# A recommender tower on one core: first transfers ordered by need, dummy matmuls on zeros, one fold moved, and a last layer in four column groups

## The chip, the core and the metric

The kernel runs on one core of a Trainium2 chip. The metric is the device time of one execution in microseconds (us), the median of three runs. Engines are named TensorE (PE in the profile, its weight loads PEld), VectorE (DVE), ScalarE (ACT), GpSimd (POOL) and SyncE (SP, which only issues transfers here).

## What is computed

For 1024 samples, 32 embedding tables of 64 numbers are looked up; every pair of the 32 fields is combined through its own 64x64 matrix, and the 496 results and 16 dense features go through a small network. All is float32.

```python
e = jnp.stack([tbl_0[ids[:, 0]], ..., tbl_31[ids[:, 31]]], axis=1)   # 1024 x 32 x 64
p, q = e[:, ids_x, :], e[:, ids_y, :]                                # the 496 pairs x < y
z = einsum('bpj,bpj->bp', einsum('bpi,pij->bpj', p, w), q)           # 1024 x 496
h = concatenate([z, dense_ctx], axis=1)                              # 1024 x 512
h = maximum(h @ W_top1 + b_top1, 0)
h = maximum(h @ W_top2 + b_top2, 0)                                  # 1024 x 256
y = h @ W_top3                                                       # 1024 x 1
```

## The kernel before

**Stages and steps.** The batch is cut into five stages of 128, 128, 256, 256 and 256 samples (`STAGES`). A stage has 31 steps. A step multiplies one tile of 4x128 weight columns (256 KB, fetched for each step of each stage into a ring of eight, `W_RING`) with the transposed embeddings `xs`, into PSUM (`products_of_unit`, L608). A step is one unit of two PSUM banks in the stages of 128 samples and two units in those of 256; three such buffers (`PS_BUFS`) stand between TensorE and VectorE. VectorE multiplies each unit with the partner fields (`multiply_unit`, L506 and L520) into a ring `prod`, which holds nine steps of 256 samples. TensorE sums over the partitions by matmuls with a window of ones, into four column groups of 32 (`sum_step`, L639), the result collecting in one bank, `zacc`, from which ScalarE copies a block every eight steps (L442) and VectorE the last one (L535).

**Order.** Everything is written out by hand. `BUNDLES` says after which step which couples of fields are transposed (L590) from the gathered rows, `SUMS_AT` after which step the sums have come how far, as (step, sums done). A product step that was folded, that is, whose two halves were added beforehand, needs one round of 8 matmul records for its sum instead of two. `FOLDS_AT` puts such folds on VectorE (L529) after a given step, `POOL_FOLDED` puts folds of the last stage on GpSimd (L376), which does them after its last gather. In the last stage VectorE folds step 12, after step 13. Each matmul in float32 shows as two records in the profile.

**Rows and tables.** GpSimd issues 252 indirect gathers (L369), one for 128 rows of one field, in the order of the bundles: four for bundle 0, four for bundle 1, and so on. Bundle 2 isn't gathered: its four tables of 250 KB are loaded whole by ScalarE's queue, VectorE makes one-hots from the ids (L479) and TensorE looks the rows up (L581). After a bundle is transposed ScalarE copies it out of PSUM (`xs`, L398) and makes the partner copies (`quarters`, `special`, L408 to L428).

**Start.** SyncE's queue issues in order: the first ids, the identity matrix, weights 0, `numbers`, the ids for the look-up (256 KB), the two windows of ones, the rest of the ids, then weights 1 to 7 without a wait. The identity and the two windows share one semaphore, `consts_loaded`. Ahead of bundles 0, 2, 4 and 5 TensorE does 4, 4, 4 and 2 dummy matmuls of the identity with itself (`CLOCK_KEPT`, `keep_clock`, L566), once all three constants are there. Bundle 0 comes ahead of step 0, bundles 1, 2 and 3 in this order ahead of step 2, bundle 4 ahead of step 5 and bundle 5 ahead of step 9.

**The network.** The first half of the batch goes through it within stage 3 (the fourth), one group of matmuls at each step of `MLP_AT`; the second half after the last step, its first layer in parts around the last sums. The third layer is two matmuls into one partition of the bank `tps`:

```python
for kb in range(H2 // P):
    done = nc.tensor.matmul(bank[0:1, :], wt3[:, kb:kb + 1], h2s[:, kb, :], ...)
```

ScalarE copies 1x512 numbers out of PSUM (in the profile of the tail L454), and SyncE stores them.

## Time and profile before

| what | value |
|---|---|
| runs before | 428.17, 428.72, 428.96 us (median 428.72) |
| profiled execution | 429.1 us, its span 427.2 us |
| TensorE busy | 404.8 us, 95% of the span, 4770 matmul records |
| VectorE busy | 336.9 us, 79% |
| GpSimd busy | 305.7 us, 72% |
| ScalarE busy | 184.3 us, 43% |
| mean granted clock of TensorE | 0.992 |
| transfers | 53.29 MB, mean 125 GB/s |

The page of the profile groups instructions by line; the timeline lists them in order of time, equal neighbours merged, with the idle time of the engine before the first of them in brackets and what ended it. Times count from the first instruction of the span. A granted clock of 1.00 is 2.4 GHz, 0.50 is 1.2 GHz.

### The profile page before, as it was taken

The page shows a single profiled execution, that of the slowest core. Times are in us where ns is not written, and L with a number is a line of the kernel's source. Part 1 is how long each engine was busy: PE and PEld are TensorE (multiplying, and loading weights), DVE is VectorE, ACT ScalarE, POOL GpSimd, SP SyncE. Part 2 cuts the span into 40 slices and gives each one's busy share as a digit, 9 for nine tenths or more (in the row PEclk, how much of TensorE's full clock was granted, in tenths as well). Part 3 has the DMA queues.
Part 4 walks back from the last instruction along what each step waited for, and adds up shares of the span by engine and source line. Part 5 has one row for each costly group of instructions (what it writes and reads, how often), then busy time and mean ns, then how long its engine had stood idle before and what let it go on. Part 6 is the DMA issues. An engine that isn't in the chain of part 4 may idle for free.

```text
span 427.2 us, 11522 instructions
## 1 busy us (share of the span) xinstructions
PE 404.8 (95%) x4770; PEld 294.6 (69%) x4770; DVE 336.9 (79%) x371; ACT 184.3 (43%) x506; POOL 305.7 (72%) x281
## 2 busy tenths in 40 slices
PE   0889998999999999999999999999999998999997
PEld 0779998898887677677765656557657676667542
DVE  0349778589988889999998899857999989899400
ACT  1287566391655465225761146405648361000021
POOL 5877777777777777777777777777778965859400
PEclk9999999999999999999999999999999999999999
DMA  6847767476747444544343344333443432320000
GB/s 159 246 126 214 233 181 225 123 229 199 197 132 259 139 102 127 146 121 110 106 125 97 82 117 122 104 75 81 123 120 97 120 81 93 100 75 2 2 0 0
DMA packets 32830, 53.29 MB, mean 125 GB/s; under 512 B 7638, under 2 KB 7894, under 8 KB 32652
## 3 DMA queue, kind: packets, MB, share of 16 engines
q1 hardware_dynamic: 24196, 43.27, 33.0%
q0 software_dynamic: 8064, 8.27, 9.9%
q10 hardware_dynamic: 520, 1.02, 0.8%
q8 instruction: 38, 0.62, 0.6%
q14 instruction: 12, 0.10, 0.1%
HBM read 52.54 MB, written 0.00 MB: 123 GB/s over the span
## 4 chain that ended last, share of the span: by engine, by line
PE 78%; ACT 7%; DVE 6%; issue 5%; DMA 2%; POOL 1%; DVEq 0%
PE pbuf L608 45%; PE zacc L639 17%; ACT quarters L436 4%; PE tps L590 4%; DVE prod L506 4%; PE pbuf L646 3%; PE tps L646 3%; DVE prod L529 2%; DMA rows<-tbl_d,idx 2%; PE tps L652 2%; PE pbuf L652 2%; ACT xs L398 1%; PE tps L658 1%; PE tps L581 1%; POOL rows L369 1%
## 5 line engine op out<-in xcount | busy, mean ns | idle before, releaser
L369 POOL DMA_INDIRECT rows<-tbl_d,idx x252 | 246.6, 979 | 78.8 <-issue 75.9
L506 DVE TENSOR_TENSOR prod<-pbuf,quarters 128x1024 f32<-128x1024 f32 x224 | 259.3, 1216 | 46.2 <-PE pbuf L608 32.0
L608 PE MATMUL pbuf<-xs,weights 64*128 64x256 f32 (+1 forms) x2480 | 246.0, 347 | 5.1 <-DVE prod L506 4.0
L608 PEld LDWEIGHTS pbuf<-xs,weights 64*128 64x128 f32 x2480 | 199.5, 190 | 48.7 <-issue 28.7
L639 PE MATMUL zacc<-prod,window 128*32 128x256 f32 (+1 forms) x1968 | 92.2, 333 | 2.1 <-ACT zs L442 1.8
L436 ACT ACTIVATE quarters<-tps 32x256 f32<-32x256 f32 (+1 forms) x256 | 86.2, 337 | 2.7
L639 PEld LDWEIGHTS zacc<-prod,window 128*32 128x32 f32 x1968 | 55.4, 110 | 33.4 <-issue 7.9
L376 POOL TENSOR_TENSOR prod<-prod 128x1024 f32<-128x1024 f32 x25 | 58.8, 2382 | 15.3 <-DVE prod L506 15.2
L398 ACT ACTIVATE xs<-tps 128x512 f32<-128x512 f32 (+1 forms) x33 | 18.7, 566 | 89.1 <-PE tps L590 88.3
L529 DVE TENSOR_TENSOR prod<-prod 128x512 f32<-128x512 f32 (+1 forms) x78 | 45.8, 637 | 0.1
L442 ACT ACTIVATE zs<-zacc 128x256 f32<-128x256 f32 (+1 forms) x15 | 5.1, 342 | 80.9 <-PE zacc L639 80.8
L520 DVE TENSOR_TENSOR prod<-pbuf,special 128x512 f32<-128x512 f32 (+1 forms) x40 | 21.7, 574 | 0.3 <-PE pbuf L608 0.3
L590 PE MATMUL tps<-ident,rows 128*128 128x128 f32 x120 | 20.5, 292 | 0.5 <-DMA rows<-tbl_d,idx 0.5
L590 PEld LDWEIGHTS tps<-ident,rows 128*128 128x128 f32 x120 | 12.9, 143 | 9.7 <-issue 9.0
L566 PE MATMUL tps<-ident 128*128 128x128 f32 x24 | 4.8, 364 | 11.6 <-DMA window<-window_d 11.6
L646 PE MATMUL tps<-zs,wt 128*128 128x512 f32 x32 | 14.8, 604 | 0.0
L646 PE MATMUL pbuf<-zs,wt 128*128 128x512 f32 x32 | 14.2, 598 | 0.0
L520 DVE TENSOR_TENSOR prod<-pbuf,xs 128x512 f32<-128x512 f32 (+1 forms) x20 | 11.5, 574 | 1.5 <-PE pbuf L608 1.5
L479 DVE TENSOR_TENSOR prod<-wt,numbers 125x1024 f32<-125x1024 int32 x4 | 4.6, 1221 | 9.8 <-DMA wt<-small_ids_d 9.8
L566 PEld LDWEIGHTS tps<-ident 128*128 128x128 f32 x24 | 4.3, 266 | 11.7 <-issue 11.6
L535 DVE TENSOR_TENSOR zs<-zacc,dense 128x256 f32<-128x256 f32 (+1 forms) x5 | 1.8, 366 | 12.4 <-PE zacc L639 12.4
L646 PEld LDWEIGHTS pbuf<-zs,wt 128*128 128x128 f32 x32 | 5.9, 190 | 7.4 <-issue 7.4
(33 smaller groups left out, 119.3 us busy)
## 6 DMA issues: line engine op xcount, KB each, us to landing
weights<-wtiles_d SPq DMA_DIRECT2D x155, 256.0 KB
rows<-tbl_d,idx POOLq DMA_INDIRECT x252, 2.8
wt<-wtop_d SPq DMA_DIRECT2D x1, 1024.0 KB
zs<-tbl_d ACTq DMA_DIRECT2D x4, 250.0 KB
dense<-dense_d SPq DMA_DIRECT2D x1, 512.0 KB, 4.5
wt<-wtop_d SPq DMA_DIRECT2D x1, 512.0 KB
wt<-small_ids_d SPq DMA_DIRECT2D x1, 256.0 KB, 7.1
idx<-ids_d SPq DMA_DIRECT2D x1, 112.0 KB, 8.5
```

What stands on the lines that cost most here:

```text
L369: pool.indirect_dma_start(rows[:, c % ROWS_RING, f * EMBED:(f + 1) * EMBED], None, tables[2 * j + f], bass.IndirectOffsetOnAxis(ap=idx[:, ...
L376: nc.gpsimd.tensor_tensor(both[:, :, 0, :], both[:, :, 0, :], both[:, :, 1, :], ALU.add).then_inc(pool_folded, 1)
L398: nc.scalar.activation(xs[:, slot:slot + couples, 0:cols], of, ACT.Copy).then_inc(x_ready, 1)
L436: done = nc.scalar.activation(quarters[PART * n:PART * (n + 1), number % Q_RING, part, 0:cols], of[at:at + PART, n // 2 * cols:(n // 2 + 1 ...
L506: done = nc.vector.tensor_tensor(to, of, q, ALU.mult)
L520: done = nc.vector.tensor_tensor(to[:, :, h, :], of, q, ALU.mult)
L529: nc.vector.tensor_tensor(both[:, :, 0, :], both[:, :, 0, :], both[:, :, 1, :], ALU.add).then_inc(folded, 1)
L590: done = nc.tensor.transpose(tps[:, c * P:(c + 1) * P], rows[:, (start + c) % ROWS_RING, :], ident[:])
L608: done = nc.tensor.matmul(to[:, n, :], weights[a:a + EMBED, b % W_RING, duo * P:(duo + 1) * P], xs[a:a + EMBED, x_slot(s, i // 2), 0:cols] ...
L639: done = nc.tensor.matmul(zacc[32 * g:32 * (g + 1), 0:cols], ones_at, products_at(s, k, at, 1), start=(n == 0 and part == 0), stop=((n == ...
L646: done = nc.tensor.matmul(bank, wt1[:, kb, m * P:(m + 1) * P], zs[:, kb, h * COLS:(h + 1) * COLS], start=(kb == 0), stop=(kb == BLOCKS - 1))
L652: done = nc.tensor.matmul(bank, wt2[:, kb, m * P:(m + 1) * P], h1s[:, kb, :], start=(kb == 0), stop=(kb == H1 // P - 1))
```

## The change

- SyncE's queue: weights 1 come right after the look-up ids; then the queue waits for the second pair of tables (`tables_loaded[1]`), issues weights 2 to 4, waits for all four gathers of bundle 1 (`gathered[1]`), and issues the rest of the ids, the two windows and the further weights. ScalarE's queue issues the second pair of tables only when the gathers of bundle 0 have landed.
- The identity has a semaphore of its own; the windows have another, for which the first sum waits.
- Dummies: 24 ahead of bundle 0 and 4 ahead of bundle 1, none later, on a tile of zeros that VectorE sets at the start.
- In stages 2 and 3 one group of sums each is left out and its sums join the next group.
- The fold of step 12 of the last stage goes from VectorE to GpSimd, which has 26 folds then.
- The third layer becomes eight matmuls of 32 weight columns (of which one is used) on 128 samples each, in four column groups; the result is 128 samples on each of partitions 0, 32, 64 and 96, copied as 128x128 and stored as four rows.

```diff
-W_FIRST = 3
+W_FIRST = 5
...
     ((4, 3), (6, 6), (8, 8), (11, 11), (13, 13), (17, 15), (20, 16), (22, 18), (24, 21), (27, 24), (29, 27),
-     (30, 28), (32, 31)),
-    ((8, 8), (11, 9), (15, 12), (19, 16), (22, 19), (25, 21), (27, 24), (31, 29), (33, 30), (36, 31)),
+     (32, 31)),
+    ((8, 8), (11, 9), (15, 12), (19, 16), (25, 21), (27, 24), (31, 29), (33, 30), (36, 31)),
...
-    {13: (12,)},
+    {},
...
-    0, 1, 2, 3, 4, 5, 7, 8, 10, 11, 13, 14, 15, 16, 17, 18, 20, 21, 23, 24, 25, 26, 27, 28, 29
+    0, 1, 2, 3, 4, 5, 7, 8, 10, 11, 12, 13, 14, 15, 16, 17, 18, 20, 21, 23, 24, 25, 26, 27, 28, 29
...
-CLOCK_KEPT = (4, 0, 4, 0, 4, 2)
+CLOCK_KEPT = (24, 4, 0, 0, 0, 0)
...
-        wt3 = sb("wt3", [P, H2 // P])
+        wt3 = sb("wt3", [P, H2 // P, 32])
...
+        zeros = h2s[:, 0, 0:P]
...
-            return h1s[0:1, h, :]
+            return h1s[:, h, 0:P]
...
             sp.dma_start(some_ids[:, 0:COLS], small_ids.to_broadcast([P, COLS])).then_inc(some_ids_loaded, 16)
-            sp.dma_start(window[:], ones).then_inc(consts_loaded, 16)
-            sp.dma_start(window4[:], ones4).then_inc(consts_loaded, 16)
+            load_weights(1)
+
+            sp.wait_ge(tables_loaded[1], 16 * 2)
+            for b in range(2, W_FIRST):
+                load_weights(b)
+            sp.wait_ge(gathered[1], 16 * 4)
             sp.dma_start(idx[:, 2 * COUPLES:], ids[:, 2 * COUPLES:]).then_inc(ids_loaded, 16)
-            for b in range(1, W_FIRST):
-                load_weights(b)
+            sp.dma_start(window[:], ones).then_inc(windows_loaded, 16)
+            sp.dma_start(window4[:], ones4).then_inc(windows_loaded, 16)
...
-                sp.dma_start(out[:, h * COLS:(h + 1) * COLS], ys(h)).then_inc(y_stored, 16)
+                sp.dma_start(out[QUAD * h:QUAD * (h + 1), :], ys(h)[0:P:32, :]).then_inc(y_stored, 16)
...
+                else:
+                    act.wait_ge(gathered[0], 16 * 4)
...
-                    done = nc.scalar.activation(ys(h), bank[0:1, :], ACT.Copy)
+                    done = nc.scalar.activation(ys(h), bank[:, 0:P], ACT.Copy)
...
+            nc.vector.memset(zeros, 0.0).then_inc(zeroed, 1)
...
-                pe.wait_ge(consts_loaded, 3 * 16)
+                pe.wait_ge(zeroed, 1)
                 for n in range(matmuls):
-                    nc.tensor.matmul(bank[:, 0:P], ident[:], ident[:], start=True, stop=True)
+                    nc.tensor.matmul(bank[:, 0:P], zeros, zeros, start=True, stop=True)
...
-                pe.wait_ge(consts_loaded, 3 * 16)
+                pe.wait_ge(ident_loaded, 16)
...
+                    pe.wait_ge(windows_loaded, 2 * 16)
...
                 for kb in range(H2 // P):
-                    done = nc.tensor.matmul(bank[0:1, :], wt3[:, kb:kb + 1], h2s[:, kb, :],
-                                            start=(kb == 0), stop=(kb == H2 // P - 1))
+                    for g in range(QUAD):
+                        done = nc.tensor.matmul(bank[32 * g:32 * (g + 1), 0:P], wt3[:, kb, :],
+                                                h2s[:, kb, g * P:(g + 1) * P],
+                                                start=(kb == 0), stop=(kb == H2 // P - 1))
```

## Rows read from the trace of the kernel before

**Rows 1.** the costliest groups: line, engine, operation; busy us, mean ns; idle before, releaser
```profile
L369 POOL DMA_INDIRECT rows<-tbl_d,idx x252 | 246.6, 979 | 78.8 <-issue 75.9
```

**Rows 2.** timeline, start: begin us, us, engine, line, operation, [idle before it <- releaser]
```profile
6.61 0.95 POOL L369 DMA_INDIRECT rows<-tbl_d,idx  x1 [0.31 <-issue]
...
11.59 2.04 PE L566 MATMUL tps<-ident 128*128 128x128 f32 x8 [11.59 <-DMA window<-window_d]
...
12.15 1.97 POOL L369 DMA_INDIRECT rows<-tbl_d,idx  x1 [0.30 <-issue]
...
14.18 0.66 PE L590 MATMUL tps<-ident,rows 128*128 128x128 f32 x2 [0.54 <-DMA rows<-tbl_d,idx]
...
15.41 3.79 PE L608 MATMUL pbuf<-xs,weights 64*128 64x128 f32 x32 [0.56 <-ACT xs L398]
...
19.12 0.68 PE L590 MATMUL zacc<-ident,rows 128*128 128x128 f32 x2
...
20.63 3.71 PE L581 MATMUL tps<-prod,zs 125*64 125x128 f32 x64
...
24.64 2.06 PE L608 MATMUL pbuf<-xs,weights 64*128 64x128 f32 x32
...
28.35 1.16 PE L608 MATMUL pbuf<-xs,weights 64*128 64x128 f32 x16 [1.66 <-DVE prod L506]
...
75.20 3.26 PE L639 MATMUL zacc<-prod,window 128*32 128x128 f32 x112 [1.52 <-ACT zs L442]
```

**Rows 3.** the gathers' line: duration ns min/median/max, time to landing; all, 6:14, 150.5:161
```profile
L369 POOL DMA_INDIRECT rows<-tbl_d,idx x252: 941/947/1969, 2.7 to 324.9; - x126
...
DMA to landing us min/median/max: 6.2/6.7/7.4
...
DMA to landing us min/median/max: 2.4/3.0/3.6
```

**Rows 4.** timeline, a late bundle: its last gather, its transposes
```profile
159.73 0.95 POOL L369 DMA_INDIRECT rows<-tbl_d,idx  x1 [0.30 <-issue]
...
167.44 0.66 PE L590 MATMUL tps<-ident,rows 128*128 128x128 f32 x4
```

**Rows 5.** timeline of the last stage
```profile
325.96 18.64 POOL L376 TENSOR_TENSOR prod<-prod 128x1024 f32<-128x1024 f32 x8
...
336.22 1.50 PE L639 MATMUL zacc<-prod,window 128*32 128x256 f32 x24
...
343.82 2.80 PE L639 MATMUL zacc<-prod,window 128*32 128x256 f32 x48
...
354.78 3.44 DVE L529 TENSOR_TENSOR prod<-prod 128x512 f32<-128x512 f32 x2
...
359.41 4.70 PE L608 MATMUL pbuf<-xs,weights 64*128 64x256 f32 x24 [1.53 <-DVE prod L506]
...
366.81 11.40 DVE L506 TENSOR_TENSOR prod<-pbuf,quarters 128x1024 f32<-128x1024 f32 x10 [1.44 <-PE pbuf L608]
...
384.09 3.72 PE L608 MATMUL pbuf<-xs,weights 64*128 64x256 f32 x32
```

**Rows 6.** stretches: from:to, length, busy by engine, granted clock, DMA share, GB/s
```profile
30.00:31.00 1.00, 1.00 (x7) 1.00 (x6) 0.21 (x1) 0.95 (x4) 0.70 (x2) 0.50 0.44 61
...
361.00:364.00 3.00, 3.00 (x16) 2.29 (x12) 2.88 (x3) 0.00 (x0) 3.00 (x2) 0.50 0.34 93
...
364.00:365.00 1.00, 1.00 (x18) 0.56 (x20) 0.86 (x1) 0.00 (x0) 1.00 (x1) 0.79 0.00 0
```

**Rows 7.** timeline: sums on 128 columns, a copy, the tail
```profile
15.30 0.31 ACT L416 ACTIVATE special<-xs 64x128 f32<-64x128 f32 x1
...
103.78 0.65 PE L639 MATMUL zacc<-prod,window 128*32 128x128 f32 x16
...
423.09 1.88 PE L658 MATMUL tps<-h2s,wt 128*1 128x512 f32 x4 [0.78 <-ACT h2s L452]
...
425.01 0.59 ACT L454 ACTIVATE h1s<-tps 1x512 f32<-1x512 f32 x1 [1.97 <-PE tps L658]
```

More of the change, by code:

```diff
@@ L276, in build @@
         dense_loaded = sem("dense_loaded")
-        consts_loaded = sem("consts_loaded")
+        ident_loaded = sem("ident_loaded")
+        windows_loaded = sem("windows_loaded")
+        zeroed = sem("zeroed")
         mlp_loaded = sem("mlp_loaded")
@@ L327, in _ @@
             sp.dma_start(idx[:, 0:2 * COUPLES], ids[:, 0:2 * COUPLES]).then_inc(first_ids_loaded, 16)
-            sp.dma_start(ident[:], eye).then_inc(consts_loaded, 16)
+            sp.dma_start(ident[:], eye).then_inc(ident_loaded, 16)
             load_weights(0)
@@ L759 @@
         dense_rows[free[n]] = dense[:, n]
+    wt3 = np.zeros((P, H2 // P, 32), np.float32)
+    wt3[:, :, 0] = np.asarray(inputs["W_top3"]).reshape(H2 // P, P).T
     window = np.zeros((P, 62), np.float32)
@@ L778 @@
         "btop2_d": np.asarray(inputs["b_top2"]).reshape(H2 // P, P).T,
-        "wtop3_d": np.asarray(inputs["W_top3"]).reshape(H2 // P, P).T,
+        "wtop3_d": wt3,
         "dense_d": dense_rows,
@@ L791 @@
           for k, v in arrays.items()}
-    out = nc.dram_tensor("y_d", (1, BATCH), mb.dt.float32, kind="ExternalOutput").ap()
+    out = nc.dram_tensor("y_d", (CHUNKS, P), mb.dt.float32, kind="ExternalOutput").ap()
     build(nc, out, ap["ids_d"], [ap[f"tbl_{f}_d"] for f in ORDER], ap["wtiles_d"], ap["wtop1_d"],
```

## The prediction

> **What bounds the kernel now.** I read the page first. TensorE is busy for 95% of the 427.2 us span, as the table above says, and GpSimd spends 246.6 us in gathers plus 78.8 us between them, nearly all of it its own issue [rows 1]. So there are two streams: TensorE's, almost without holes, and that of the 252 gathers, which runs from 2.7 us without a wait until its folds begin at 325.96 us [rows 3, 5]. The gather stream is therefore a fixed clock: an earlier TensorE doesn't make it earlier. The profiled execution took 429.1 us, 1.9 us more than its span and 0.4 us more than the median of the runs, 428.72 us.
>
> Then the timeline of the first 32 us [rows 2]: TensorE's first useful work is the transposes at 14.18 us. They waited for the fourth gather, issued at 6.61 us; gathers issued there take 6.2 to 7.4 us to land, against 2.4 to 3.6 us later [rows 3], since the weights of eight steps and four tables are in flight. The two steps at 15.41 us take 3.79 us for 32 records, the same 32 take 2.06 us at 24.64 us: TensorE ran at half speed there, although the granted clock is given as full before 29 us. Last, the timeline of the last stage and of the tail [rows 5, 7], and the stretches by granted clock [rows 6]: a VectorE fold is followed by the longest late hole in TensorE's work, and that hole by a stretch at 0.50, the lower of the two levels, 1.2 GHz.
>
> **The start.** The fourth gather with 3.0 us to landing [rows 3] is there at 9.6 us. The 24 dummies are 48 records, from about 0.8 us, as they wait only for one small memset. A record took 2.04/8 = 0.255 us at half speed [rows 2], so 0.13 us at full speed. All cold they end at 0.8 + 12.2 = 13.0 us; if the speed rises 4 to 8 us after their begin (in the rows the engine is still slow at 19.2 us, 8 us after its first dummy, with holes between) they end at 9.0 to 11.0 us. So the first transposes move from 14.18 us to about 10 us. Their two steps then take 2.06 us, and the four dummies on bundle 1 fill a wait: its eighth gather is issued at 12.15 us (TensorE has nothing to do with that) and lands 3.0 us later, at 15.2 us, instead of being used at 19.12 us. The looked-up bundle (3.71 us) stands next in the queue, now without its four dummies. It ended at 24.34 us and will end at about 15.3 + 0.4 + 3.7 = 19.4 us, 4.9 us earlier. The copies of ScalarE, on which the step at 28.35 us hung, follow it. The dummies on two later bundles go too, and the half clock at 30 us [rows 6] may go; but that can't be cashed, because the gathers are due then.
>
> What is moved: weights 2 to 4 now wait in SP's queue for the second pair of tables, and behind them the rest of the ids, both windows and weights 5 to 7 for bundle 1's gathers, about 15 us. Step 2 starts at about 19.5 us, so weights issued at 13 us have 6 us; the ids are wanted at 39 us, the windows at the first sums (45 us). All of these are hidden; without cover a weight transfer would cost the some 3 us that one takes to land. ScalarE's two table issues behind bundle 0's gathers take 0.8 us, and the tables then have until 15.7 us. VectorE's one-hots stretch gathers (the one at 12.15 us takes 1.97 us against a median of 0.947 us) [rows 2, 3]; they come earlier now, which can delay the fourth gather by 0.5 us.
>
> How much of the 4.9 us lives on is decided by the gathers. The gather issued at 159.73 us has landed by 162.7 us, its transposes run at 167.44 us [rows 4]: room of 4.7 us. The tightest bundles have 4 to 5 us. I take 4.5 us after the start (bounds 2.5 and 5.5).
>
> **The middle.** The third layer of the first half of the batch sits in TensorE's queue: 4 records, 1.88 us, at 423.09 us in the tail and the same in the fourth stage [rows 7]. The new form is 16 records of 128x32 on 128 columns, exactly the 0.65 us of the sums at 103.78 us [rows 7]: 1.2 us less, twice. Two groups of sums fewer: 24 records take 1.50 us and 48 take 2.80 us [rows 5], so 8 cost 0.43 us and a group 0.2 us beyond; of that 0.14 us isn't overlapped, together 0.3 us. The sum of step 16 of the fourth stage now comes after step 25, and the ring of products holds nine such steps, so VectorE must hold its products of step 25 until then; about 1.4 us in which it was idle near there anyway. I cost it at nothing; uncovered it would be 1.4 us. TensorE comes to the last stage about 4.5 + 1.2 + 0.3 = 6.0 us ahead.
>
> **The last stage cashes only part of this.** GpSimd folds products there, and begins when its gathers are over. Eight folds take 18.64 us from 325.96 us [rows 5], 2.33 us each: the third is done at 332.95 us, the seventh at 342.27 us. The third sum starts at 336.22 + 0.87 = 337.1 us, so it can move by 4.1 us at most, and TensorE waits 1.9 us. In the next group, five sums (one of them double) stand from 343.82 us, and the last, which needs the seventh fold, starts at 345.98 us: it can move by 345.98 − 342.27 = 3.7 us. **So 3.7 us is what start and middle are worth together**, and this holds for any gain at the start above 2.2 us. Later folds, the added one included, are in time: at 2.33 us each fold 12 would be done at 351.6 us and fold 14 at about 357 us, while the sums of these steps, at 359.41 + 4.65 = 364.1 us now, would start at 364.1 − 3.7 − 1.5 − 1.7 = 357.2 us, the one of step 14 0.9 us after. Were the added fold not covered, it would cost up to 2.3 us.
>
> **The fold.** VectorE's two half folds of step 12 take 3.44 us at 354.78 us (one normally 0.68 us; GpSimd's fold runs beside them), and TensorE waits 1.53 us until 359.41 us [rows 5]. Without them VectorE waits for TensorE instead. This gives 1.53 us. Then the clock stands at 0.50 for 3 us and at 0.79 for one more [rows 6], which costs 3 x 0.50 + 0.21 = 1.7 us. TensorE had just been idle for 1.53 us, as it had been for 1.66 us before the earlier stretch at 0.50 [rows 2, 6]. I count it as given back (bounds 0 and 1.7). Against it: ten of VectorE's products take 11.40 us [rows 5], 1.14 us each, two to a step; TensorE needs 3.72/4 = 0.93 us for the same unit, and the hole and the slow stretch let VectorE catch up. With three buffers VectorE eats 0.2 us a unit of a lead of some 0.6 us (2.8 us for three of TensorE's units, less 0.93 us and 1.14 us and the handing over), and sums between give it back. Adding up steps 14 to 30, I get about 0.5 us of new waits (bounds 0 and 1.5).
>
> **The tail.** Third layer 1.88 − 0.65 = 1.24 us; the copy of 1x512 takes 0.59 us, one of 64x128 takes 0.31 us [rows 7], and 128 columns on all partitions should cost the same: 0.28 us. Four stored rows instead of one: nothing, at worst 0.3 us.
>
> In TensorEngine Tiling (Array Packing), section Key Properties, the Trainium skill says that a change of the tiling mode drains the engine, which speaks against putting a layer of 128x32 tiles behind full ones. In this trace a whole group of sums carries 0.2 us beyond its records, and in the tail TensorE is idle before the third layer anyway; by the rule the two layers would give 2.2 us in place of 2.5 us.
>
> Sum: 3.7 + 1.53 + 1.7 − 0.5 + 1.24 + 0.28 = 7.95, **8.0 us**. The profiled execution's 429.1 us becomes 421.1 us, the median 428.72 us becomes 420.7 us.
>
> **The rivals.**
> - *A new fall of the clock.* The wait of 1.9 us at the third sum is of the kind that stood before both falls. It costs 1.7 us, of which the later wait of 0.4 us takes back 0.4: total gain 6.7 us, 422.0 us. Against it: the hole of 1.52 us before 75.20 us [rows 2] brought none. Chance 0.2.
> - *The start gives less than 2.2 us*, for instance because zeros don't count as work for the clock. Then dummies end at 13.0 us, the first steps stay cold, and only 1.2 us is won: 1.2 + 1.5 = 2.7 in place of 3.7, total 7.0, 421.7 us; with nothing won at the start, 422.9 us. Chance 0.12. In the Trainium skill, page TensorE: Matmul & The Clock Gate, section What's actually happening, the clock is set by how busy the array has lately been; by that rule zeros count as any data do. No row here shows a matmul on zeros.
> - *VectorE becomes the bound of the last stage.* It needs 2.3 us a step, TensorE 1.9 us and the sums. It would eat the whole 1.7 us: 422.4 us. Against it: it had been idle 1.44 us at 366.8 us [rows 5], with TensorE at full speed again. Chance 0.08.
> - *More comes through*: the gathers end 1 us sooner, since fewer collide with VectorE's folds. 419.7 us or less. Chance 0.1.
> - *Slower than before.* The gather stream slips. Its mean is 979 ns against a median of 947 ns [rows 1, 3], 8 us in all, through gathers stretched while VectorE works from SBUF to SBUF. VectorE's folds now fall elsewhere between the gathers. The fixed clock and with it the kernel would slip one for one; it decides from 8.0 us, that is when this excess doubles. 76 folds against 252 gathers make that unlikely: 0.03, at 429.5 us or more.
>
> **How the numbers follow.** The forecast itself has 0.47: 420.7 us, own range 419.9 to 421.6 us. What is within 0.2% (0.9 us) this kernel's measurement can't tell from no change. The cases below 422.9 us and above 419.0 us hold more than 8 in 10, so I give 419.0 to 423.2 us. All cases but the last are faster by over 1%: faster 0.95, same 0.02 (a slip of 7 to 9 us, or nothing working), slower 0.03.
>
> **What would show it.** First transposes at 9.5 to 11 us, 32 records of the first steps in 2.1 us; the last gather again ending near 326 us; TensorE waiting for GpSimd's folds about 331 and 341 us; no 1.5 us hole after step 14, no clock at half near 360 us; the third layer 0.65 us, twice. Wrong it would be if the gathers end elsewhere than 325 to 327 us, if the clock falls again, or if VectorE holds TensorE back for more than 1.5 us in the last stage.

## The result, and the profile after

The changed kernel takes 422.86 us (median of 4 runs, 422.35 to 423.82), the one before, measured beside it, 428.83 us (4 runs). The ratio is 0.9872, 95% interval 0.985 to 0.9895: 5.5 us faster, by the interval 4.5 to 6.4, where 8.0 us was forecast. On the 428.72 us of the forecast the ratio makes 423.23 us, just beyond the 423.2 us at which the range given ends. The profiled executions differ by 6.75 us (429.1 and 422.35 us), the spans by 6.9 us.

The start of the changed kernel, from its timeline (columns as in [rows 2]):

```profile
1.15 8.48 PE L577 MATMUL tps<-h2s 128*128 128x128 f32 x48 [1.15 <-DVE h2s L548]
...
6.55 0.94 POOL L377 DMA_INDIRECT rows<-tbl_d,idx  x1 [0.30 <-issue]
...
8.93 4.63 DVE L489 TENSOR_TENSOR prod<-wt,numbers 125x1024 f32<-125x1024 int32 x4 [7.93 <-DMA wt<-small_ids_d]
9.05 1.92 POOL L377 DMA_INDIRECT rows<-tbl_d,idx  x1 [0.30 <-issue]
11.28 1.96 POOL L377 DMA_INDIRECT rows<-tbl_d,idx  x1 [0.30 <-issue]
...
11.62 0.41 PE L601 MATMUL tps<-ident,rows 128*128 128x128 f32 x2 [1.99 <-DMA rows<-tbl_d,idx]
12.20 1.28 ACT L408 ACT_TABLE_LOAD   x1 [12.20 <-DMA rows<-tbl_d,idx]
...
13.55 0.94 POOL L377 DMA_INDIRECT rows<-tbl_d,idx  x1 [0.30 <-issue]
...
14.02 3.67 PE L619 MATMUL pbuf<-xs,weights 64*128 64x128 f32 x32 [1.99 <-ACT xs L408]
...
18.61 0.38 PE L601 MATMUL zacc<-ident,rows 128*128 128x128 f32 x2
18.93 3.71 PE L592 MATMUL tps<-prod,zs 125*64 125x128 f32 x64
...
24.07 0.41 PE L601 MATMUL zacc<-ident,rows 128*128 128x128 f32 x2 [1.43 <-DMA rows<-tbl_d,idx]
```

The dummies end at 9.6 us, as expected, and the transposes are at full speed (0.41 us, 0.66 in [rows 2]). But the transposes run at 11.62, not 10; the two steps after them at 14.02, and again at half speed (3.67 us for 32 records, 2.06 us at full speed in [rows 2]). The eighth gather is issued at 13.55 us, 1.4 us later than before. The looked-up bundle ends at 22.6 us; it was to end at 19.4. The gathers issued between 9 and 14 us, in the line's view:

```profile
L377 POOL DMA_INDIRECT rows<-tbl_d,idx x3: 945/1923/1964, 9.1 to 13.5; - x3
...
DMA to landing us min/median/max: 3.4/4.6/5.0
```

4.6 us to land, not 3.0. Yet little else moves up to 14 us, as the windows from 10 to 18 us show (length, busy by engine, granted clock, DMA share, GB/s):

```profile
10.00:12.00 2.00, 0.38 (x2) 0.20 (x2) 2.00 (x3) 0.00 (x0) 1.70 (x2) 1.00 0.22 66
12.00:14.00 2.00, 0.03 (x1) 0.01 (x1) 1.56 (x2) 1.76 (x3) 1.70 (x2) 1.00 0.26 52
14.00:16.00 2.00, 1.98 (x18) 2.00 (x20) 0.00 (x0) 1.14 (x4) 1.43 (x2) 0.51 0.57 143
16.00:18.00 2.00, 2.00 (x21) 1.88 (x19) 0.00 (x0) 0.00 (x0) 1.65 (x2) 0.64 0.42 125
```

Fourth stage, last stage and tail of the changed kernel:

```profile
309.29 0.64 PE L672 MATMUL tps<-h2s,wt 128*32 128x128 f32 x16
...
311.69 1.13 PE L619 MATMUL pbuf<-xs,weights 64*128 64x256 f32 x8 [0.69 <-DVE prod L516]
...
325.63 0.94 POOL L377 DMA_INDIRECT rows<-tbl_d,idx  x1 [0.30 <-issue]
...
337.19 0.66 PE L601 MATMUL tps<-ident,rows 128*128 128x128 f32 x4
...
358.40 1.50 PE L651 MATMUL zacc<-prod,window 128*32 128x256 f32 x24
359.84 5.86 PE L619 MATMUL pbuf<-xs,weights 64*128 64x256 f32 x48
...
417.30 0.64 PE L672 MATMUL tps<-h2s,wt 128*32 128x128 f32 x16 [0.78 <-ACT h2s L462]
418.01 0.28 ACT L464 ACTIVATE h1s<-tps 128x128 f32<-128x128 f32 x1 [0.76 <-PE tps L672]
```

The third layer takes 0.64 us, but behind it TensorE waits 0.69 us for VectorE, where it had not waited (its last wait before the old layer was 0.21 us). The gathers end at 326.6 us. The hole of 1.53 us and the half-speed stretch of [rows 5, 6] are gone. TensorE's lead over the kernel before, read between the same work in both timelines:

| place | before, us | after, us | lead, us | forecast |
|---|---|---|---|---|
| bundle of [rows 4] | 167.44 | 165.25 | 2.2 | 4.5 |
| behind the third sum of the last stage | 339.58 | 337.19 | 2.4 | 3.7 (clipped from 6.0) |
| sums behind the removed hole | 364.04 | 358.40 | 5.6 | 6.9 |
| third layer, tail [rows 7] | 423.09 | 417.30 | 5.8 | 6.4 |
| end of the span | 427.2 | 420.3 | 6.9 | 8.0 |

In these two executions, then, the whole shortfall is at the start (2.2 for 4.5 us) and in the fourth stage (0.2 for 1.5 us), and the folds of GpSimd clip nothing.

A lead read from one pair of executions is uncertain by about a microsecond. Up to the bundle of [rows 4] the kernel before, the third layer alone and the fold alone (both below) are the same code, and they reach it at 167.44, 167.89 and 168.38 us.

### The profile page after: what moved, and what is told of

Its sections match the earlier page's. It is cut to its first block, busy times and chain, and to the rows that moved or that the text cites. A ratio compares the mean times of both kernels' runs of the same rounds, so it can differ in the third digit from the quotient of the medians.

```text
span 420.3 us, 11627 instructions
## 1 busy us (share of the span) xinstructions
PE 405.1 (96%) x4822; PEld 298.0 (71%) x4822; DVE 333.7 (79%) x370; ACT 183.4 (44%) x506; POOL 308.4 (73%) x282
## 3 DMA queue, kind: packets, MB, share of 16 engines
q0 software_dynamic: 8064, 8.27, 10.4%
## 4 chain that ended last, share of the span: by engine, by line
PE 81%; ACT 9%; issue 3%; DVE 3%; DMA 2%; POOL 1%; ACTq 0%; DVEq 0%
PE pbuf L619 48%; PE zacc L651 19%; ACT quarters L446 5%; PE tps L601 4%; PE pbuf L658 3%; PE tps L658 3%; DVE prod L516 2%; PE tps L664 2%; PE pbuf L664 2%; DVE prod L539 1%; DMA rows<-tbl_d,idx 1%; ACT xs L408 1%; POOL rows L377 1%; DMA idx<-ids_d 0%; ACT L408 0%
## 5 line engine op out<-in xcount | busy, mean ns | idle before, releaser
L384 POOL TENSOR_TENSOR prod<-prod 128x1024 f32<-128x1024 f32 x26 | 60.7, 2363 | 6.9 <-DVE prod L516 6.5
L539 DVE TENSOR_TENSOR prod<-prod 128x512 f32<-128x512 f32 (+1 forms) x76 | 42.4, 607 | 0.1
L601 PEld LDWEIGHTS tps<-ident,rows 128*128 128x128 f32 x120 | 12.5, 141 | 11.4 <-issue 10.7
L530 DVE TENSOR_TENSOR prod<-pbuf,xs 128x512 f32<-128x512 f32 (+1 forms) x20 | 11.4, 572 | 1.5 <-PE pbuf L619 1.5
L460 ACT ACTIVATE h1s<-pbuf,b 128x512 f32<-128x512 f32 x4 | 2.7, 687 | 18.9 <-PE pbuf L658 18.9
L658 PEld LDWEIGHTS tps<-zs,wt 128*128 128x128 f32 x32 | 5.8, 190 | 7.1 <-issue 7.1
```

Source lines behind the costliest of these rows:

```text
L384: nc.gpsimd.tensor_tensor(both[:, :, 0, :], both[:, :, 0, :], both[:, :, 1, :], ALU.add).then_inc(pool_folded, 1)
L530: done = nc.vector.tensor_tensor(to[:, :, h, :], of, q, ALU.mult)
L539: nc.vector.tensor_tensor(both[:, :, 0, :], both[:, :, 0, :], both[:, :, 1, :], ALU.add).then_inc(folded, 1)
L601: done = nc.tensor.transpose(tps[:, c * P:(c + 1) * P], rows[:, (start + c) % ROWS_RING, :], ident[:])
L658: done = nc.tensor.matmul(bank, wt1[:, kb, m * P:(m + 1) * P], zs[:, kb, h * COLS:(h + 1) * COLS], start=(kb == 0), stop=(kb == BLOCKS - 1))
```

## The experiments

**The parts by themselves.** Four kernels, each the kernel before with some of the parts. They were measured together, beside the kernel before (median of 26 runs 428.75 us).

Start alone:

```diff
-W_FIRST = 3
+W_FIRST = 5
...
-CLOCK_KEPT = (4, 0, 4, 0, 4, 2)
+CLOCK_KEPT = (24, 4, 0, 0, 0, 0)
...
+                    act.wait_ge(gathered[0], 16 * 4)
```

> The kernel before with the start of the change alone: staged transfers, 24 and 4 dummies on zeros. Theory 1: 2.2 us less than before, with the first steps again at half speed and the bundles 4 and 5 waiting for their gathers. Theory 2: about 0 us at the end, though TensorE is 2.2 us ahead at 100 us. My prediction's terms would give 3.7 us, cut by GpSimd's folds in the last stage.

Everything but the start (fold, two sums, third layer):

```diff
-     (30, 28), (32, 31)),
+     (32, 31)),
...
-    {13: (12,)},
+    {},
...
+                    for g in range(QUAD):
```

> The kernel before with all of the change but the start: the fold of step 12 to GpSimd, two groups of sums fewer, the third layer in four column groups; first transfers and dummies as before. Theory 1 (the parts add up, and the start is worth the 2.2 us by which the changed kernel's first large bundles are ahead): 6.9 - 2.2 = 4.7 us less than before. Theory 2 (the start is worth nothing in the end, as the last stage absorbs it): about 6.9 us less. Theory 3 (the start is worth more than 2.2 us, because an earlier TensorE also avoids other waits): less than 4 us.

The fold alone, and the third layer alone:

```diff
-    {13: (12,)},
+    {},
...
-    0, 1, 2, 3, 4, 5, 7, 8, 10, 11, 13, 14, 15, 16, 17, 18, 20, 21, 23, 24, 25, 26, 27, 28, 29
+    0, 1, 2, 3, 4, 5, 7, 8, 10, 11, 12, 13, 14, 15, 16, 17, 18, 20, 21, 23, 24, 25, 26, 27, 28, 29
```

> The kernel before with one edit: the fold of step 12 of the last stage on GpSimd instead of VectorE. Theory 1 (hole of 1.53 us and half clock of 1.7 us both go): 3.2 us less. Rival (the clock's fall isn't tied to the hole and comes anyway): 1.5 us less, a stretch at 0.50 still in the last stage.

```diff
+                    for g in range(QUAD):
+                        done = nc.tensor.matmul(bank[32 * g:32 * (g + 1), 0:P], wt3[:, kb, :],
+                                                h2s[:, kb, g * P:(g + 1) * P],
```

> The kernel before with one edit: the third layer in four column groups, its copy and its store. Theory 1 (the tail gives 1.24 + 0.3 us less 0.4 us for the store; the same layer in the fourth stage gives nothing, because VectorE is the bound there and TensorE waits for it): 1.2 us less. Rival (both layers count, as predicted): 2.4 us less.

| kernel | median us (runs) | ratio, 95% interval | gain, us |
|---|---|---|---|
| start alone | 426.77 (12) | 0.9963 [0.9944, 0.9982] | 1.6 |
| all but the start | 425.04 (6) | 0.9916 [0.9887, 0.9945] | 3.6 |
| fold alone | 426.21 (9) | 0.9942 [0.992, 0.9964] | 2.5 |
| third layer alone | 427.68 (12) | 0.9978 [0.9958, 0.9997] | 0.9 |

The parts add up, within their intervals of about 1 us to either side: 1.6 + 3.6 = 5.2 for 5.5 us, 2.5 + 0.9 = 3.4 for 3.6 us. The start, counted at 3.7 us together with the middle, gives 1.6 us.

The start alone is also the one with the lower clock: its twelve executions have a mean granted clock of 0.984 to 0.996, the six of all but the start 0.999 or 1.00. The lower mean comes with the new start: once the dummies have raised the clock, it falls in the pause before the steps. (The first steps of the kernel before are as slow, 3.79 us in [rows 2], but its clock is given as full there.) In the profile of the changed kernel the clock is back at full before the four dummies of bundle 1 (1.16 us for 8 records), in that of the start alone it isn't: they take 2.07 us, the granted clock is 0.50 from 14 to 20 us, and the look-up starts at 20.66 us and not at 18.93.

 The timeline of the third layer alone shows that the wait behind it is its own doing:

```profile
312.27 0.64 PE L659 MATMUL tps<-h2s,wt 128*32 128x128 f32 x16
312.85 1.13 PE L608 MATMUL pbuf<-xs,weights 64*128 64x256 f32 x8
314.67 1.14 PE L608 MATMUL pbuf<-xs,weights 64*128 64x256 f32 x8 [0.69 <-DVE prod L506]
```

The 1.88 us of the old layer had let VectorE catch up; of the 1.24 us saved there 0.69 us are handed straight back, and the rest follows: the next single sum starts at 325.10 us, 12.83 us after the layer, in the changed kernel at 322.12 us, 12.83 us after it too, and in the kernel before 12.79 us after the old layer. The third layer gains nothing in the fourth stage. The kernel before shows why:

```profile
296.72 4.62 DVE L506 TENSOR_TENSOR prod<-pbuf,quarters 128x1024 f32<-128x1024 f32 x4 [0.16 <-PE pbuf L608]
...
311.73 1.88 PE L658 MATMUL tps<-h2s,wt 128*1 128x512 f32 x4
...
324.52 0.64 PE L639 MATMUL zacc<-prod,window 128*32 128x256 f32 x8
...
338.84 2.35 DVE L506 TENSOR_TENSOR prod<-pbuf,quarters 128x1024 f32<-128x1024 f32 x2 [0.28 <-PE pbuf L608]
```

Between these two pauses of VectorE, from 297 to 338 us, it is busy without a break. Time saved by TensorE there has nothing to shorten.

And the start alone, in its last stage, shows what the removed hole costs when no fall of the clock follows it:

```profile
355.67 1.89 PE L619 MATMUL pbuf<-xs,weights 64*128 64x256 f32 x16
359.10 3.40 PE L619 MATMUL pbuf<-xs,weights 64*128 64x256 f32 x24 [1.54 <-DVE prod L516]
```

24 records in 3.40 us; in [rows 5] they took 4.70 us. The same hole, and the clock stayed up. From behind the third sum of the last stage to the sums behind the hole it is 24.46 us in the kernel before, 23.15 us in the third layer alone (339.58 to 364.04, 340.17 to 363.32: hole, no fall) and 21.22 us in the fold alone (340.64 to 361.86: neither). So the hole costs 1.9 us, of which 1.53 us show as a wait, and the fall 1.3 us.

Of 57 timed executions of the kernel before beside all the experiments, 35 had a mean granted clock of 1.00 (median 428.37 us), 19 of 0.996 (429.37) and 3 of 0.992 (430.68), which is that of the profiled one. So the fall at 361 us is an event of a minority, and most of its cost is not in the median.

The experiments that follow were measured in three more groups, and the kernel before had a median of 428.99, 429.37 and 428.27 us beside them. Kernels of different groups are therefore compared by their ratios.

**ScalarE's table load.** In the changed kernel it runs at 12.20 us, behind the new wait, and delays the first copy by 1.3 us. Here a one-column activation ahead of the wait brings it forward:

```diff
+            act.wait_ge(zeroed, 1)
+            nc.scalar.activation(h2s[:, 1, 0:1], zeros[:, 0:1], ACT.Copy)
             for c, j in enumerate(LOOKED_UP):
```

> The changed kernel with one small ScalarE activation on the zeros ahead of its queue's first wait, so that the table of its functions is loaded at about 1 us instead of at 12.2 us, between the first transposes and their copy. Theory A (the gathers set the start: the fourth lands at 11.5 us, the eighth at 18.2 us, and bundles 3 and 4 too wait for theirs): the first steps start 1.3 us earlier and maybe warm, but from bundle 1 on nothing moves, within 0.3 us of the changed kernel. Theory B (the late table load and the half clock that follows it cost the start its gain): 1.5 to 3 us less than the changed kernel.

422.21 us (5 runs), ratio 0.9839 [0.981, 0.9867]. The timeline of its start:

```profile
12.68 3.49 PE L621 MATMUL pbuf<-xs,weights 64*128 64x128 f32 x32 [0.72 <-ACT xs L410]
16.10 1.16 PE L579 MATMUL zacc<-h2s 128*128 128x128 f32 x8
18.11 0.41 PE L603 MATMUL zacc<-ident,rows 128*128 128x128 f32 x2 [0.85 <-DMA rows<-tbl_d,idx]
18.45 3.71 PE L594 MATMUL tps<-prod,zs 125*64 125x128 f32 x64
23.71 0.41 PE L603 MATMUL zacc<-ident,rows 128*128 128x128 f32 x2 [1.55 <-DMA rows<-tbl_d,idx]
```

The steps move by 1.3 us, and then TensorE waits for bundles 1 and 3 instead. At 308 us the kernel stands where the changed one does, within 0.2 us. What bounds the start of this kernel is the landing of gathers.

**The weights behind bundle 3.** Another suspect is the burst of weights from 20 us on. SP's second wait was put on bundle 3:

```diff
-            sp.wait_ge(gathered[1], 16 * 4)
+            sp.wait_ge(gathered[3], 16 * 4)
```

> The changed kernel with SyncE's second wait on the gathers of bundle 3 instead of bundle 1, so that the ids, windows and weights 5 to 7 are issued at about 24 us instead of 19 us. Theory A1 (these transfers slow the gathers that land at 23.9 and 28.2 us): bundle 3 lands 2 us earlier, 1 us less in all. Theory A2 (a gather's landing depends on the gathers' own queue, not on these transfers): bundle 3 lands as before, and weights 5 to 7 come too late for step 5, so 0 to 2 us more.

423.78 us (6 runs), ratio 0.9879 [0.9851, 0.9907]. Bundle 4 lands at 25.3 us in place of 28.2, but bundle 5 at 34.1 in place of 33.0: the burst has moved, and nothing is won. With the early table load as well it is 422.57 us, 0.9848 [0.982, 0.9875]; with the early load and the weights spread over both waits 422.94 us, 0.9847 [0.9817, 0.9877]. Neither beats the early table load alone.

**No dummies.**

```diff
-CLOCK_KEPT = (24, 4, 0, 0, 0, 0)
+CLOCK_KEPT = (0, 0, 0, 0, 0, 0)
```

> The changed kernel without any dummy matmul. Theory A (the first 24 bring nothing here, since the clock has fallen again when the steps start; the four on bundle 1 join the steps and the look-up into one busy stretch): look-up of bundle 2 at half speed for a part, 1 to 2 us more than the changed kernel. Rival (gathers hide all of it): within 0.3 us. Rival of the prediction (dummies carry most of the start's gain): 2 us more or worse.

424.16 us (6 runs), ratio 0.9895 [0.9858, 0.9932], against the 0.9872 of the changed kernel. Its timeline:

```profile
11.68 0.66 PE L601 MATMUL tps<-ident,rows 128*128 128x128 f32 x2 [11.68 <-DMA rows<-tbl_d,idx]
14.08 3.79 PE L619 MATMUL pbuf<-xs,weights 64*128 64x128 f32 x32 [1.74 <-ACT xs L408]
18.02 0.66 PE L601 MATMUL zacc<-ident,rows 128*128 128x128 f32 x2 [0.15 <-DMA rows<-tbl_d,idx]
18.61 4.16 PE L592 MATMUL tps<-prod,zs 125*64 125x128 f32 x64
```

With dummies the transposes take 0.41 and 0.38 us and the look-up 3.71 us, but the steps at 14 us are at half speed in both kernels. The dummies end at 9.6 us and nothing fills the 4 us until the steps. By the ratios they are worth about 1 us, but the intervals overlap, and the profiles don't show it at the start: both kernels reach the bundle at 34 us together (33.95 us with dummies, 33.93 us without). The 2.2 us between them at the bundle of [rows 4] (165.25 and 167.44 us) arise on the same code in between, in part in two waits of 0.72 and 0.76 us for which the profile shows no cause. What the dummies give is open; it isn't the 1.7 us that steps at full speed would have given.

**The one-hots.** Two gathers of bundle 1 take 1.92 and 1.96 us beside VectorE's one-hots. Here the one-hots are 32 instructions on one tensor and one number per partition, on top of the early table load (a comparison of two tensors before):

```diff
-                    nc.vector.tensor_tensor(
+                    for t in range(K_TILES):
+                        done = nc.vector.tensor_scalar(
+                            one_hots(c)[:, f, t, :], some_ids[0:K_ROWS, n * P:(n + 1) * P],
+                            numbers[0:K_ROWS, t:t + 1], None, ALU.is_equal)
```

> The changed kernel with the early table load, and the four one-hots built by 32 VectorE instructions with one SBUF tensor each (the number as a scalar per partition) instead of four with two. Theory C (a gather issued while VectorE reads two tensors from SBUF takes 1.9 instead of 0.95 us, twice, and these 2 us hold back bundle 1 and all bundles after it at the start): the eighth gather is issued near 12 us instead of 13.5 us, bundle 1 lands 1.5 us earlier, 1 to 1.5 us less than with the early table load alone (422.2 us). Rival D (the gathers' landing is set by the transfers in flight): issued earlier, but landing within 0.5 us of before, no change of time. Rival E (the new form also locks GpSimd out, and for longer): more time.

421.94 us (6 runs), ratio 0.9825 [0.9797, 0.9854]. Gathers issued from 9 to 14 us, with the landing times:

```profile
L377 POOL DMA_INDIRECT rows<-tbl_d,idx x4: 944/974/1062, 9.0 to 12.9; - x4
...
DMA to landing us min/median/max: 2.6/3.2/5.7
```

The stretch is gone and the eighth gather is issued at 11.7 us, 1.9 us earlier, yet bundle 1 lands at 17.4 us: the gather in question takes 5.7 us. TensorE comes to it only at 18.42 us, as here too the half speed lasts over the four dummies (2.07 us, clock 0.50 from 12 to 18 us). What bundle 3 then gains goes into waits for VectorE at 26.7 and 30.5 us (1.80 and 1.18 us). The gathers of the whole kernel end at 323.3 us, the kernel does not: their stream is not what sets the end.

**One fold less in the fourth stage**, on top of the early table load: the fold of step 29 is left undone by VectorE and summed in two rounds by TensorE, to see whether it makes the 0.69 us of wait:

```diff
- 30: (28, 29)},
+ 30: (28,)},
```

> The changed kernel with the early table load, and VectorE's fold of step 29 of the fourth stage left out, so that its sum takes two rounds. Theory F (at the end of the fourth stage VectorE is the bound: TensorE waits 0.69 us for it after the shortened third layer, and the 1.2 us saved there are lost): VectorE gains 1.28 us, TensorE pays 0.43 us, 0.5 to 0.8 us less. Rival (TensorE is the bound there): 0.4 us more.

422.32 us (5 runs), ratio 0.9829 [0.9803, 0.9855]; the wait of 0.69 us stands unchanged. It could not have gone: VectorE's folds of steps 28 and 29 begin at 315.8 us, and the wait ends at 312.4 us. What the edit does reach is the end of the loss: the 32 records at 318 us take 3.73 us again, as in the kernel before, and 4.04 us with the fold, but the second round of sums costs 0.43 us.

**Is the clip real?** Also on top of the early table load, part of TensorE's work in the fourth stage is left out here, so that it comes 6.9 us early to the last stage; the first layer of the first half then sums two of its blocks only.

```diff
-                    done = first_layer(h, tps[:], n, range(BLOCKS))
+                    done = first_layer(h, tps[:], n, [0, BLOCKS - 1])
```

> The changed kernel with the early table load, with half of the first layer's matmuls of the first half of the batch left out (blocks 1 and 2 of 4; so y isn't complete), which takes 4 x 1.7 = 6.9 us from TensorE in the fourth stage. Theory G (the prediction's clip: GpSimd's folds begin only after the last gather, near 326 us, and TensorE waits for the third and the seventh of them): TensorE enters the last stage 6 to 7 us further ahead, waits 3 us or more near 331 us, and the kernel gets only about 1.4 us faster. Rival (folds aren't the limit): 5 to 7 us faster. Rival (VectorE already bounds the fourth stage): 1 to 3 us faster with no wait for GpSimd.

422.37 us (5 runs), ratio 0.9843 [0.9817, 0.987]: with 6.9 us less work, no faster than the kernel with it. Its last stage:

```profile
330.17 0.64 PE L653 MATMUL zacc<-prod,window 128*32 128x256 f32 x8
331.59 0.64 PE L653 MATMUL zacc<-prod,window 128*32 128x256 f32 x8 [0.78 <-POOL prod L384]
333.90 0.64 PE L653 MATMUL zacc<-prod,window 128*32 128x256 f32 x8 [1.67 <-POOL prod L384]
```

```profile
326.77 9.29 POOL L384 TENSOR_TENSOR prod<-prod 128x1024 f32<-128x1024 f32 x4
```

New waits for VectorE had already cut the lead to 3.8 us; the second and the third fold cut it to 0.9 us, and a wait of 0.19 us for the seventh at 343.19 us leaves 0.5 us. The ceiling of the forecast exists, and it hangs lower than the 3.7 us given: the folds of the changed kernel begin at 326.68 us, 0.7 us later than before, so the seventh is done at 343.0 us, and the sum that needs it stood at 345.98 us: 3.0 us. With its 2.4 us the changed kernel is 0.6 us away from it.

**What holds the gathers back.** The trace keeps the moment at which each queue reports its share of a transfer. A gather of bundle 1 has 16 such marks. A pair of tables for the look-up (125 rows, 250 KB each) has 12 in all: two early ones and, for each table, five late ones. In the early-table kernel the second pair, issued at 11.4 us, has them at 15.18 to 15.49 and at 17.41 to 17.78 us; the seventh and eighth gathers, issued at 11.17 and 13.44 us with one semaphore, have 22 at 15.3 to 16.2 and ten at 17.2 to 17.97 us. With 32 one-hots the eighth stands by itself: eleven marks at 15.04 to 15.38 and five at 16.74 to 17.36 us. So each table perhaps lies on five queues, 25 rows each, and the gathers stand behind it on these five. The Trainium skill, page DMA: Bandwidth & Descriptors, section Why a DMA increments its semaphore by 16 and not by 1, has such a rule: a transfer takes the largest number of engines, up to 16, that divides its slowest dimension, and the issuer writes the rest of the 16 at once. By it 125 rows go to 5 engines, and a pair of tables gives 2 x (5 + 1) = 12 marks, as in the trace. Three kernels test whether this holds back the gathers. First, the second pair only after bundle 1, with early table load and 32 one-hots:

```diff
-                    act.wait_ge(gathered[0], 16 * 4)
+                    act.wait_ge(gathered[1], 16 * 4)
```

> The changed kernel with the table load of ScalarE ahead of its first wait and the one-hots built in 32 instructions, and with the second pair of tables issued only when the second bundle's four pairs of gathers are in (in place of the first bundle's). In the kernel without this edit the second bundle's last gathers were issued at 13 us and landed at 17.4, while the second pair of tables was in flight (issued 11.4, landed 17.8; its two transfers of 250 KB leave landing marks of 5 queues each, where a gather leaves 16). Theory A, the gathers queue behind the tables on those few queues: without tables in flight the second bundle lands by 14.5 to 15.5 us, and the look-up then waits for its tables until 21 to 22 us; total 422 to 425. Theory B, a gather takes 4 to 5 us to land by itself at this point: the second bundle still lands at 17 to 18, and the rest is 2 to 4 us later.

424.62 us (4 runs), ratio 0.9924 [0.9908, 0.9939]. Its gathers issued from 9 to 14 us:

```profile
L377 POOL DMA_INDIRECT rows<-tbl_d,idx x4: 943/980/1067, 9.0 to 12.9; - x4
...
DMA to landing us min/median/max: 2.4/2.4/2.9
```

Bundle 1 lands at 13.99 us, 3.4 us earlier than with the tables beside it. The last gather takes 2.4 us here when no table is in flight. (The kernel is slower: ScalarE's first copy now stands behind the longer wait, the look-up gets its tables at 20.4 us, and the clock is at half from 29.4 us on once more.) Then the tables split in two transfers each, again with early table load and 32 one-hots:

```diff
-                    act.dma_start(table_at(2 * c + f), tables[2 * j + f].rearrange("(p t) e -> p (t e)", t=K_TILES)
-                                  ).then_inc(tables_loaded[c], 16)
+                    to, of = table_at(2 * c + f), tables[2 * j + f].rearrange("(p t) e -> p (t e)", t=K_TILES)
+                    for a, z in ((0, 112), (112, K_ROWS)):
+                        act.dma_start(to[a:z], of[a:z]).then_inc(tables_loaded[c], 16)
```

> The same base (early table load, 32 one-hot instructions), second pair of tables issued at once behind the first bundle as in the changed kernel, but each table of 125 rows is loaded as 112 rows and 13 rows, so that the first part has 16 equal shares. Theory A (a transfer of 125 rows is put on 5 queues, 25 rows each, which stay busy for about 4 us and hold back the gathers' shares there): the pairs of tables land in 2 to 3 us in place of 6 to 9, the first bundle lands at 9.5 to 10.5 in place of 11.4, the second at 14.5 to 15.5 in place of 17.4, the look-up follows at once, and the total is 419.5 to 421.5 (clipped by the folds of GpSimd at 420). Theory B (gathers' own latency): tables and gathers land as before within 0.5 us, total 421.5 to 422.5.

421.19 us (5 runs), ratio 0.9842 [0.9825, 0.9859]. This is the lowest median here, but not the lowest ratio: the kernel before was quicker too in this group (428.27 us), and the 32 one-hots without the split have 0.9825. That the split makes the kernel faster than these isn't shown. Against the changed kernel the ratios differ by 1.3 us (the intervals overlap a little), the profiled spans by 1.6 us (418.7 against 420.3 us), early table load and one-hots included. What the split does show is in the transfers. A pair of tables now has 60 marks; by the page's rule 112 rows use 16 engines and 13 rows 13, which gives 2 x (16 + 13 + 1) = 60. The last marks, and the start and the last stage in its timeline:

| issued to landed, us | early table, 32 one-hots | the same, tables split |
|---|---|---|
| first pair of tables | 2.4 to 11.4 | 2.4 to 9.9 |
| bundle 0, fourth gather | 6.5 to 11.5 | 6.5 to 10.4 |
| second pair of tables | 11.6 to 18.0 | 10.4 to 14.5 |
| bundle 1, eighth gather | 11.7 to 17.4 | 11.6 to 14.7 |

```profile
10.53 0.41 PE L603 MATMUL tps<-ident,rows 128*128 128x128 f32 x2 [1.76 <-DMA rows<-tbl_d,idx]
12.61 3.48 PE L621 MATMUL pbuf<-xs,weights 64*128 64x128 f32 x32 [1.67 <-ACT xs L411]
16.01 1.16 PE L579 MATMUL zacc<-h2s 128*128 128x128 f32 x8
17.01 0.38 PE L603 MATMUL zacc<-ident,rows 128*128 128x128 f32 x2
17.32 3.71 PE L594 MATMUL tps<-prod,zs 125*64 125x128 f32 x64
...
356.81 1.50 PE L653 MATMUL zacc<-prod,window 128*32 128x256 f32 x24
```

TensorE no longer waits for bundle 1 but comes to it late itself, from its steps at half speed and its dummies. The look-up ends at 21.0 us, 1.6 us ahead of the changed kernel, and in this pair these 1.6 us reach the last stage whole (356.81 against 358.40 us). The split by itself, with the old one-hots:

> The changed kernel with the early table load and the tables split in 112 and 13 rows, the one-hots in four instructions as in the changed kernel. Theory A: first bundle at 9.5 to 10.5, second at 15 to 16 (its gathers are issued later, two of them being stretched by the one-hots), total 420 to 421.5. Theory B: as with the early table load alone, 422.0 to 422.5.

422.05 us (4 runs), ratio 0.9858 [0.9843, 0.9873]. Bundle 0 lands at 10.1 us, bundle 1 at 17.1 us, since its eighth gather is issued at 13.4 us: split and one-hots each remove one of two delays in a row, and only both together bring bundle 1 in before 17 us. TensorE makes little of it: its look-up ends at 21.3 us here and at 21.0 us with both.

## Why the prediction was wrong, point by point

The step that failed is the start: "I take 4.5 us after the start (bounds 2.5 and 5.5)". It measured 2.2 us in the profile, and 1.6 us alone by the ratio. Within it the term that failed is the landing time: 3.0 us were put for the fourth and the eighth gather, and they took 4.9 and 4.6 us. A second step failed too: the 1.2 us of the third layer in the fourth stage, of which nothing came.

- *"The fourth gather with 3.0 us to landing is there at 9.6 us."* It landed at 11.5. The 6.2 to 7.4 us of [rows 3] were put down to the weights of eight steps and four tables together. Moving the weights and the second pair of tables took it from 14.05 to 11.5 us, but the first pair stayed: spread over more queues, it lets the same gather land at 10.4 us. The remaining 0.8 us to the forecast's 9.6 us has no cause shown.
- *"It lands 3.0 us later, at 15.2 us."* Bundle 1 landed at 18.2 us, 1.4 us of it by the later issue and 1.6 us by the longer landing. The second pair of tables was moved right onto its gathers; without it the last one takes 2.4 us. And the one-hots, costed at "0.5 us" for the fourth gather, did not reach that one but stretched two gathers of bundle 1, so that the eighth went out at 13.55 us and not at 12.15.
- *The dummies* ended at 9.6 us in the forecast window and raised the clock (transposes of 0.41 us, 0.66 us without dummies), so zeros do count. By the Trainium skill, page TensorE: Matmul & The Clock Gate, section What's actually happening, the clock goes by how busy the array has lately been; the trace agrees, with a granted clock of 1.00 to 14 us and 0.51 after a pause of about 4 us in which TensorE worked for 0.4 us. Hence the two steps were not run in 2.06 us but in 3.67. The forecast had the rival of a new fall of the clock, but placed it in the last stage; it came at the start.
- *ScalarE's table load* was not in the sum: it went behind the new wait and cost the first copy 1.3 us. It turned out to be hidden by the late bundle 1.
- *The middle*, 1.2 + 0.3 us: 0.2 us came, and it stands before the third layer (304.87 against 302.49 us, a lead of 2.4 us already). The layer's 1.2 us came to nothing, as the third layer alone shows: VectorE works without a pause there. The prediction asked only what the layer costs TensorE.
- *The clip at 3.7 us* is confirmed as a mechanism (the waits for the second, third and seventh fold), stood at 3.0 us in this execution, and wasn't reached: start and middle gave 2.4 us. This is close to the forecast's own rival of a start below 2.2 us, for another reason than the one named there.
- *Hole and clock*, 1.53 + 1.7: in the profiled executions 3.24 us came, and that this is the forecast's sum is partly luck: the hole was worth 1.9 us and the fall 1.3 us. In the medians the kernel before is mostly without the fall; the fold alone gave 2.5 us (interval 1.5 to 3.4).
- *VectorE's new waits*, 0.5 us: none came; the lead grew from 5.6 to 5.8 us in the last stage, as the sums behind the hole still ran slower before (1.66 us for 1.50).
- *The tail*: 1.24 us and 0.31 us as forecast. The span shortened by 0.4 us less than the copy's end did, which leaves about 0.4 us for the store of four rows (taken as nothing, at worst 0.3); what in the store takes them isn't shown.

So the profiled pair adds up: 2.4 + 3.24 + 0.2 + 1.24 + 0.3 − 0.4 = 7.0 us, against 6.9 us of span. From there to the 5.5 us of the ratio it is in part the choice of the pair. The profile of the kernel before caught two falls of the clock, which most of its executions don't have. That of the changed kernel is the fastest of its four (422.35, 422.39, 423.32 and 423.82 us, clock 0.996, 0.996, 0.992 and 0.988). Half speed from 14.0 to 17.4 us makes 0.996 by itself, so the two slower ones had more of it; no trace of them was kept. The 5.5 us have an interval of 4.5 to 6.4 us, and the difference of the two medians is 6.0 us.

Still open: why the clock fell behind the same 1.5 us hole in some executions and not in others; why the new start is followed by a longer stretch at half speed in some; and what the start would give with dummies that reach to the steps, which wasn't tried.

## What to carry to other kernels

When a transfer is late, ask on which queues it stands and not only how busy the DMA is on the mean: a share of 0.2 to 0.6 hid five queues on which the gathers stood behind a table. Give a transfer a number of rows that divides evenly over all queues, or split it until it does; here this brought the transfers in earlier, while a gain in the kernel's time wasn't shown. Before counting time saved on one engine, look whether another works there without a pause: the third layer's 1.24 us were worth nothing where VectorE did. And count the clock's falls over many executions before one profile's stretch at half speed goes into a sum.

## What the runs showed of the hardware

- A transfer of 125 rows of 2 KB: a pair of them reports 12 marks and takes 9.0 us beside weights (6.4 us beside gathers); cut into 112 and 13 rows it reports 60 marks and takes 7.5 and 4.1 us.
- Gathers issued at 9 to 14 us land in 2.4 to 2.9 us when the second pair of tables is held back, and in up to 5.7 us beside it (6.3 us without dummies).
- A comparison of two tensors on VectorE (125x1024) stretched the gathers beside it from 0.94 us to 1.92 and 1.96 us; 32 comparisons with one number per partition took longer in all (6.66 us for 4.63) and left them at 0.95 to 1.06 us.
- 48 records of matmuls on zeros took 8.48 us from 1.15 us on, and the clock rose during them: the transposes behind took 0.41 us, 0.66 us without them.
- A hole of 1.53 us in TensorE's work before 24 records was followed by 4.70 us for them in one profile and 3.40 us in two.
